# Spreading the attention reciprocals by transfers instead of by matrix products

### What is the reference?

```python
q = elu(xn @ Wq) + 1; k = elu(xn @ Wk) + 1; v = xn @ Wv; g = sigmoid(xn @ Wg + bg)
kv = einsum('bhnd,bhne->bhde', k, v)
z = 1.0 / clip(einsum('bhnd,bhd->bhn', q, k.sum(axis=-2)), 1e-06)
out = einsum('bhnd,bhde->bhne', q * SCALE, kv)
x = x + layernorm((out * z[..., None] * g) @ Wo)

x_prev = x2 shifted by one token             # x2 = layernorm(x)
xr = mu_r * x2 + (1.0 - mu_r) * x_prev       # xk likewise with mu_k
r = sigmoid(xr @ W_r.T); k_act = square(relu(xk @ W_k.T))
x = x + layernorm(r * (k_act @ W_v.T))
```

### What does the change do?

The denominators are formed with one row for each head in four groups of rows, one group for each 128 tokens, so one VectorE reciprocal of 128 columns serves a batch. The SyncE queue writes these rows to DRAM and reads them back with each head's row repeated on 64 rows, in eight transfers of two chunks for 64 rows. The transposes of den and zt, the products with the 0/1 matrix, and its table go. The gate takes the numerators from PSUM first and the reciprocals from SBUF second. In the feed-forward part r and v come out with tokens on the rows, so the transposes of `mix_t` go. The numerators of a batch are spread between the gate projections and the key projections, and the order of steps on all engines is changed with it.

```diff
@@ constants
-            for copy in range(2):
-                col = 2 * (j // 4) + s + 4 * copy
-                sel[DW * (j % 4) + col, h // 2, D * (h % 2):D * (h % 2) + D] = 1.0
-                denmask[D * s:D * s + D, j, col] = 1.0
+            denmask[D * s:D * s + D, j, head_of(j, s)] = 1.0
...
-        gbank = [ybank[n] for n in (0, 1, 3, 0, 1, 3, 1, 3)]
+        gbank = [(ybank[0], ybank[1], abank[1])[c % 3] for c in range(NC)]
...
-        den, z = sb("den", [P, T]), sb("z", [P, T], F32R)
-        zt = sb("zt", [P, NT, 4, DW], F32R)
+        den, recip = sb("den", [P, P]), sb("recip", [P, P])
+        z = sb("z", [P, NC, T])
+        z_all = nc.dram_tensor("z_all", (H, T), F32).ap()
@@ SyncE
+            def spread_z(b):
+                need(sp, recip_ready, b, 1, 1)
+                for t in range(NT):
+                    sp.dma_start(z_all[:, P * t:P * t + P], recip[DW * t:DW * t + H, :]).then_inc(z_out, 16)
+                need(sp, z_out, b, 16 * NT, 16 * NT)
+                for i in range(QUADS):
+                    for s in range(2):
+                        sp.dma_start(z[D * s:D * s + D, 2 * i:2 * i + 2, :],
+                                     z_all.rearrange("(c s) n -> s c n", s=2)[s:s + 1, 2 * i:2 * i + 2, :]
+                                     .to_broadcast([D, 2, T])).then_inc(z_in[i], 16)
             def body(b, par, two):
                 load_x(b + 1)
                 load_residual(b - 1, 1 - par)
+                spread_z(b)
                 if two:
                     store(b - 2)
@@ TensorE, denominators
-                need(pe, o_ready, b, NC, -1)
-                for half in range(2):
-                    for j in range(4):
-                        c = 4 * half + j
-                        mm = pe.matmul(ybank[2][DW * j:DW * j + DW, :], ksum_w[:, c, :], q[:, c, :],
-                                       start=half == 0, stop=half == 1, tile_position=(0, DW * j),
+                need(pe, gn_ready, b, NC, -1)
+                for c in range(NC):
+                    for t in range(NT):
+                        mm = pe.matmul(ybank[2][DW * t:DW * t + DW, 0:P], ksum_w[:, c, :], q[:, c, P * t:P * t + P],
+                                       start=c == 0, stop=c == NC - 1, tile_position=(0, DW * t),
                                        skip_group_check=True)
                 mm.then_inc(den_ready, 1)
-            def transpose_den(b):
...
-            def transpose_z(b):
...
-            def broadcast_z(b, c, banks):
...
@@ TensorE, feed-forward
+            def token_product(dst, n, src, tiles_of):
+                for t in tiles_of:
+                    mm = pe.matmul(dst[:, P * t:P * t + P], src[:, P * t:P * t + P], wm_t[:, n, :], start=True, stop=True)
+                return mm
             def tail_r(b):
                 need(pe, relu_ready, b, 1, 1)
-                pe.matmul(sbank[:, :], wm_t[:, 0, :], xr, start=True, stop=True).then_inc(mr_ready, 1)
+                token_product(sbank, 0, xr, range(NT)).then_inc(mr_ready, 1)
...
+                token_product(sbank, 2, k_act, range(NT)).then_inc(mv_ready, 1)
...
-            def tail_mix(b):
...
@@ TensorE, the steady body (add_ktx and tail steps left out)
-                transpose_den(b - 1)
+                project_g(b - 1, 1 - par, 1)
                 transpose_x(b)
+                numerators(b - 1, 0, ybank[2:4])
...
+                project_g(b - 1, 1 - par, 7)
+                numerators(b - 1, 1, ybank[2:4])
                 project_k(b, par, 0)
                 project_k(b, par, 1)
+                numerators(b - 1, 2, ybank[2:4])
                 project_k(b, par, 2)
                 project_k(b, par, 3)
+                numerators(b - 1, 3, (dbank, sbank), other=True)
@@ VectorE
             def reciprocals(b):
...
+                need(dve, den_out, b, 1, 1)
+                need(dve, z_out, b, 16 * NT, 0)
+                dve.reciprocal(recip[:, :], den[:, :]).then_inc(recip_ready, 1)
...
+            def gate_numerator(b, c, banks):
                 need(dve, th_ready, b, NC, c + 1)
+                need(dve, num_ready, b, QUADS, c // 2 + 1)
                 dve.scalar_tensor_tensor(th[:, c, :], th[:, c, :], 1.0, banks[c % 2][:, :],
+                                         ALU.add, ALU.mult).then_inc(gn_ready, 1)
+            def gate_z(b, c):
+                need(dve, gn_ready, b, NC, c + 1)
+                need(dve, z_in[c // 2], b, 32, 32)
+                dve.tensor_tensor(o[:, c, :], th[:, c, :], z[:, c, :], ALU.mult).then_inc(o_ready, 1)
```

More of the change, by code:

```diff
@@ L52, in constants @@
         for s in range(2):
-            h = head_of(j, s)
-            for copy in range(2):
-                col = 2 * (j // 4) + s + 4 * copy
-                sel[DW * (j % 4) + col, h // 2, D * (h % 2):D * (h % 2) + D] = 1.0
-                denmask[D * s:D * s + D, j, col] = 1.0
[L58 to L61, removed]
+            denmask[D * s:D * s + D, j, head_of(j, s)] = 1.0
+    last = np.zeros((1, H * KVW))
+    last[0] = np.tile([0.0] * D + [1.0] * (KVW - D), H)
+    out = np.zeros((P + 1, H * KVW))
+    out[0:P, 0:NC * DW] = denmask.reshape(P, -1)
+    out[P] = last
+    return np.ascontiguousarray(out.astype(np.float32))
 def sandwich(nc, x, Wq, Wk, Wv, Wg, bg, Wo, W_r, W_k, W_v, mu_r, mu_k, consts, fill, out):
@@ L170, in sandwich @@
         q_ready, ktx_ready, ktv_ready, kv_ready = sem("q_ready"), sem("ktx_ready"), sem("ktv_ready"), sem("kv_ready")
-        ksum_ready, den_ready, den_out, den_tr = sem("ksum_ready"), sem("den_ready"), sem("den_out"), sem("den_tr")
-        zt_step, zt_ready, z_tr = sem("zt_step"), sem("zt_ready"), sem("z_tr")
-        z_ready, num_ready, gz_ready, o_ready = sem("z_ready"), sem("num_ready"), sem("gz_ready"), sem("o_ready")
+        ksum_ready, den_ready, den_out = sem("ksum_ready"), sem("den_ready"), sem("den_out")
+        recip_ready, z_out, z_in = sem("recip_ready"), sem("z_out"), [sem(f"z_in{i}") for i in range(QUADS)]
+        num_ready, gn_ready, o_ready = sem("num_ready"), sem("gn_ready"), sem("o_ready")
         num_begun = sem("num_begun")
@@ L247, in _ @@
             load_x(1)
+            spread_z(0)
             body(1, 1, False)
@@ L255, in _ @@
             load_residual(B - 1, 1)
+            spread_z(B - 1)
             for h in range(2):
@@ L435, in numerators @@
-            def numerators(b, p, banks, spare=0):
+            def numerators(b, p, banks, other=False):
                 if p == 0:
                     need(pe, kv_ready, b, 2, 2)
[L438 to L442, removed]
+                    need(pe, q_ready, b, NC, NC)
+                    need(pe, den_out, b, 1, 1)
+                elif other:
+                    need(pe, x1_ready, b, NT, 0)
+                    need(pe, mix_ready, b, 1, -1)
+                    if isinstance(b, int) and b == 0:
+                        pe.wait_ge(wm_ready, 2)
+                elif isinstance(b, int) and b == B - 1:
+                    need(pe, th_ready, b, NC, 6)
+                    need(pe, gn_ready, b, NC, 2 * p - 2)
@@ L518, in end_r @@
                 pe.wait_ge(last["xr"], h + 1)
-                product_half(last_r[h], 0, xr, h, last["mr"])
+                token_product(last_r[h], 0, xr, range(NT)[tiles(h)]).then_inc(last["mr"], 1)
             def end_v(h):
@@ L526, in end_v @@
                     pe.wait_ge(last["xr"], 1)
[L527 to L534, removed]
+                token_product(last_v[h], 2, k_act, range(NT)[tiles(h)]).then_inc(last["mv"], 1)
             def first():
@@ L550, in first @@
                 project_k(0, 0, 6)
-                centre("g", 0)
+                project_k(0, 0, 7)
                 centre("g", 1)
-                project_k(0, 0, 7)
                 add_ktx(0, 0)
+                centre("v", 0)
                 add_ktx(0, 1)
+                project_q(0, 0, 0)
+                centre("v", 1)
+                project_q(0, 0, 1)
+                project_q(0, 0, 2)
                 add_ktx(0, 2)
-                project_q(0, 0, 0)
-                project_q(0, 0, 1)
+                project_q(0, 0, 3)
+                project_q(0, 0, 4)
                 add_ktx(0, 3)
                 add_ktx(0, 4)
[L561 to L564, removed]
                 add_ktx(0, 5)
+                transpose_wm()
+                project_q(0, 0, 5)
                 add_ktx(0, 6)
-                project_q(0, 0, 4)
-                project_q(0, 0, 5)
                 add_ktx(0, 7)
@@ L632, in body @@
                 ktv(b, 1)
-                numerators(b - 1, 3, ybank[2:4])
-                project_q(b, par, 6)
-                project_q(b, par, 7)
                 if two:
                     tail_v(b - 2)
+                project_q(b, par, 6)
+                project_out(b - 1, 2)
+                project_q(b, par, 7)
                 project_out(b - 1, 3)
                 project_out(b - 1, 4)
-                if two:
-                    tail_mix(b - 2)
                 project_out(b - 1, 5)
```

(176 more changed lines are left out.)

361 lines of the change are left out of this document (127 added, 234 removed).

### What did one profiled run look like?

How to read it: one execution, slowest core, us unless ns; L and a number is a source line. 1 busy time by engine, 2 the same in 40 slices (tenths; PEclk the granted TensorE clock), 3 DMA queues, 4 the chain that set the end, 5 groups by cost and what they waited for, 6 DMA issues and landing times.

```text
span 383.9 us, 6945 instructions
## 1 busy us (share of the span) xinstructions
PE 365.3 (95%) x1955; PEld 245.3 (64%) x1955; DVE 280.8 (73%) x708; ACT 271.8 (71%) x484; POOL 230.6 (60%) x252
## 2 busy tenths in 40 slices
PE   6999999999999999999999999999999999999963
PEld 4776766676566666676656776667656776674541
DVE  5786687389865888569865898658875886578665
ACT  6977975579576994588765995589756995649422
POOL 2563477545955667645865657656765676626843
PEclk9999999999999999999999999999999999999988
DMA  7600101000001100020000200020000100002001
GB/s 258 173 1 3 56 0 46 11 1 3 0 1 33 53 0 1 2 83 0 0 0 0 82 0 0 0 82 3 1 2 0 55 3 1 2 0 56 1 1 55
DMA packets 16509, 10.23 MB, mean 27 GB/s; under 512 B 2017, under 2 KB 15841, under 8 KB 16482
## 3 DMA queue, kind: packets, MB, share of 16 engines
q1 hardware_dynamic: 15808, 9.51, 8.4%
q10 hardware_dynamic: 674, 0.40, 0.3%
HBM read 7.81 MB, written 2.10 MB: 26 GB/s over the span
## 4 chain that ended last, share of the span: by engine, by line
PE 91%; DVE 5%; ACT 2%; issue 1%; POOL 1%; DVEq 0%; ACTq 0%; POOLq 0%
PE bank L266 21%; PE bank L268 19%; PE bank L267 19%; PE bank L451 8%; PE bank L272 5%; PE bank L411 4%; PE bank L433 4%; PE bank L374 2%; PE bank L482 2%; PE bank L491 2%; PE bank L486 2%; PE bank L290 1%; ACT e L832 1%; DVE k L1258 1%; PE bank L503 1%
## 5 line engine op out<-in xcount | busy, mean ns | idle before, releaser
L1694 POOL TENSOR_TENSOR k_lo<-k,k_hi 128x512 fp32r<-128x512 f32 x64 | 81.7, 1299 | 40.2 <-ACT k_hi L838 40.0
L1700 POOL TENSOR_TENSOR o_lo<-gate_out,o_hi 128x512 fp32r<-128x512 f32 x64 | 81.4, 1285 | 37.3 <-ACT o_hi L876 37.1
L846 ACT ACTIVATE e<-bank,minus 128x512 f32<-128x512 f32 x64 | 43.0, 682 | 36.0 <-PE bank L268 35.7
L266 PE MATMUL bank<-xt_hi,whi 128*128 128x512 f32 x128 | 57.5, 449 | 0.1
L1264 DVE SCALAR_TENSOR_TENSOR q<-e,bank 128x512 f32<-128x512 f32 x64 | 42.6, 682 | 19.7 <-ACT e L846 18.0
L857 ACT ACTIVATE gate_out<-bank,bias 128x512 f32<-128x512 f32 x64 | 43.8, 688 | 11.2 <-PE bank L268 10.9
L1258 DVE SCALAR_TENSOR_TENSOR k<-e,bank 128x512 f32<-128x512 f32 x64 | 42.4, 685 | 11.3 <-ACT e L832 8.8
L268 PE MATMUL bank<-xt_hi,wlo 128*128 128x512 f32 x128 | 50.6, 396 | 0.0
L267 PE MATMUL bank<-xt_lo,whi 128*128 128x512 f32 x128 | 50.5, 395 | 0.0
L1313 DVE TENSOR_TENSOR gate_out<-gate_out,bank 128x512 f32<-128x512 f32 x64 | 41.5, 679 | 10.5 <-PE bank L451 10.4
L876 ACT ACTIVATE o_hi<-gate_out 128x512 fp32r<-128x512 f32 x64 | 39.1, 627 | 9.2 <-DVE gate_out L1313 7.7
(11 more groups left out here) (139 smaller groups left out, 708.7 us busy)
## 6 DMA issues: line engine op xcount, KB each, us to landing
x_res<-in_L_attn_x_dram SPq DMA_DIRECT2D x8, 256.0 KB, 3.2
x_in<-in_L_attn_x_dram SPq DMA_DIRECT2D x7, 256.0 KB, 2.9
out_dram<-y_out SPq DMA_DIRECT2D x6, 256.0 KB, 2.4
cst<-in_consts_dram SPq DMA_DIRECT2D x1, 640.0 KB, 5.4
tail<-in_L_attn_Wk_dram SPq DMA_DIRECT2D x1, 512.0 KB, 5.1
tail<-in_L_attn_Wq_dram SPq DMA_DIRECT2D x1, 512.0 KB, 5.8
tail<-in_L_attn_Wg_dram SPq DMA_DIRECT2D x1, 512.0 KB, 6.9
tail<-in_L_attn_Wv_dram SPq DMA_DIRECT2D x1, 512.0 KB, 7.7
```

The costliest lines, as they stand in the source:

```text
L266: pe.matmul(dst, s_hi, m_hi, start=start, stop=False)
L846: act.activation(e[:, c % RING, :], ybank[c % 2][:, :], ACT.Exp, bias=minus1[:, 0:1]).then_inc(eq_ready, 1)
L1694: pool.tensor_tensor(k_lo[:, i % RING, :], k[:, i % RING, :], k_hi[:, i % RING, :].bitcast(F32), ALU.subtract).then_inc(klo_ready, 1)
L1700: pool.tensor_tensor(o_lo[:, c % RING, :], o[:, c, :], o_hi[:, c % RING, :].bitcast(F32), ALU.subtract).then_inc(olo_ready, 1)
```

### How long did it take before?

| what | value |
|---|---|
| time, median of 3 runs | 385.91 us (385.75 to 386.58) |
| the profiled execution, its own time | 385.74 us |
| its span in the trace | 383.9 us |
| PE busy | 365.3 us (95%) |
| DVE busy | 280.8 us (73%) |
| ACT busy | 271.8 us (71%) |
| POOL busy | 230.6 us (60%) |
| mean granted TensorE clock | 0.993 |

### What happened to the run time?

The kernel now needs 4.7% less time.

The changed kernel takes 368.13 us (median of 4 runs, 367.82 to 369.59) against 386.25 us for the kernel before on the same chip: ratio 0.9529, 95% interval 0.9486 to 0.9572, so about 18.1 us faster. The forecast was 357 us, with a range of 349 to 368: right in direction, 11 us too low, and just outside the range. The traced execution of the changed kernel is the slowest of its four, at 369.59 us, so differences of the two traces come out at 16.2 us and not 18.1.

The account below looks back on a forecast made before the run. TensorE was taken to bound the steady batches: 38.8 us removed, about 4 us added, net about 35, so 385.9 - 35 = 351 us; some 6 us given back made 357 us, range 349 to 368.

Parts of the forecast that it names:

- the price of the removed products: On TensorE: removed spread products 24.1 us plus 0.9 idle, den and zt transposes 4.8 each, mix_t 4.2; together 38.8 us.
- the 4 us added: On TensorE: extra weight changes for r and v in token rows and for short denominator products, estimated 4 us a run.
- the 6 us given back: Some 6 us lost to tighter waits between VectorE, ScalarE and TensorE and to the last batch's less hidden spread.
- TensorE bounds the kernel where the change acts, so removed work is worth its full length: Steady batches: TensorE busy 44.5 of 45 us, so removed work counts fully until another engine or new wait takes over.
- The spread should mostly hide: DRAM spread, eight 256 KB reads a batch, 3.2 us each, 26 us in sequence, should mostly hide behind TensorE work.
- The rival: VectorE blocks on a late quarter of the spread; TensorE idles 6 us in seven batches, 393 us; chance of slower 0.05.

### Why was the forecast right in direction and 11 us too low?

**The main cause of the gain.** The change takes 64 spread products (those that laid each head's reciprocal on its 64 rows) and three sets of transposes from TensorE, in an order that keeps TensorE busy through the whole batch. With 64 such products put back into the changed kernel the time rose by 13.8 us, to 381.9 us (by 12.9 us if the ratios to the kernel before are compared, since that run was made on another chip): that is 71 to 76% of the 18.1 us gained. The rest was not taken apart in the new order; in the old order r and v in token rows alone gave 1.4 us.

**The step that failed: the price of the removed products.** The forecast took the busy times of TensorE's rows, 24.1 us for the spread products with 0.9 us of idle, and 13.8 us for the transposes, 38.8 us in all. These are sums of durations, and durations of products that follow each other overlap: in the trace before, a spread product is 0.39 us long and the next one starts 0.22 us after it. Summed by start-to-start distances (from each product's start to the next one's, less TensorE's idle) the same work was 28.2 us, and the 64 products cost 13.8 us when put back, though their row read 21.8 us. The difference of 10.6 us between 38.8 and 28.2 is nearly the whole miss of 11.1: the forecast's own sum with the distances in it, 385.9 - 28.2 + 4 + 6, gives 367.7. That it closes so well is in part luck, since the forecast showed no working for the 4 us added and the 6 us given back. Such a sum over a run is not quite a price either: of the 18.9 us of the spread products, 64 times the median distance of 0.232 us makes 14.8, and the rest is longer distances, read here as short waits that the durations cover.

The Trainium skill's page "Perfetto Trace Analysis", section "Identifying the Most-Contended Engine", says that matmul busy time is no good measure of how close a kernel is to the peak, since products are pipelined. The trace agrees in that, with 0.39 us of duration for 0.22 us of spacing; the page says that they look smaller in the trace, and here each looks longer than it costs. "TensorE: Matmul & The Clock Gate", section "Back-to-back issue gap", gives about 216 ns for an isolated gap of 512 columns, and 131 ns as sustained. The 13.8 us for 64 are 0.216 us each, and a steady batch grew by 0.23 us for each, so the measurement sides with the first; no run here shows the second.

**"TensorE bounds the kernel where the change acts, so removed work is worth its full length": right in the new order, not in the old one.** With the spread products cut to an eighth of their columns in the kernel before, the time fell by only 2.3 us, and with VectorE's gating with the reciprocals cut to an eighth as well by 3.0. The key projections there took 12.0 us of a 44.0 us batch and still took 11.8 us with both cuts, while ScalarE was busy for 10.75 us of them, with exponentials and roundings in a fixed order and hardly a gap, and VectorE waited for the exponentials; that ScalarE holds this stretch is read from the trace and was not tried by itself. TensorE's busy share of 95% did not show this: durations of 0.4 us at a spacing of 0.23 can cover short waits. The new order fills the stretch differently:

| stretch of one steady batch, us | before | after |
|---|---|---|
| denominators to first key product | 8.1 | 10.0 |
| key projections | 12.0 | 11.6 |
| query projections and output, to the next denominators | 24.0 | 18.8 |

The key stretch nearly keeps its length, but where seven spread products stood it now holds one more group of numerators (1.0 us) and one more sum over keys (0.7 us). The stretch behind it is 5.2 us shorter: three groups of numerators, a sum over keys, a gate projection and the transposes of mix_t have left it. The other numerators and the gate projection now stand ahead of the keys, in the place of the transposes of den and zt. So the gain needs both: the products have to go, and the order has to put other TensorE work into the room. The forecast had the first alone and counted the reordering as a possible loss.

The windows of the changed kernel over its last two stretches show it filled:

```profile
166.00:177.60 11.60, 11.53 (x61) 7.30 (x57) 10.72 (x18) 10.31 (x20) 8.55 (x9) 1.00 0.96 225
177.60:196.40 18.80, 18.80 (x118) 15.02 (x120) 15.53 (x37) 14.82 (x26) 16.67 (x15) 1.00 0.00 0
```

**What the change adds to TensorE, 4 us in the forecast: right in size.** The feed-forward products grew by 4.7 us and the denominators by 0.3, by start-to-start sums. In a steady batch the two grew by 0.4 us; 1.8 us of the growth lie behind the last denominators, where TensorE's clock was low for part of the time.

**"The spread should mostly hide": right.** Its transfers land 5.6 us after issue (median), 7.6 us at most, where the forecast took 3.2, and VectorE waits for them three times, 2.2 us in all, of which 1.9 in the last batch. With the spread kept for the first batch only the kernel took 366.1 us, so it costs 2.1 us over the run. The rival, VectorE blocked on late quarters in every batch for 393 us, does not occur.

**The 6 us given back for tighter waits and the last batch's spread: right in size, not in kind.** By the sums above the change should gain 28.2 - 5.0 = 23.2 us; the two traces differ by 16.2 and the medians by 18.1, so 5 to 7 us were given back. They were not lost in the steady batches: from one batch's denominators to the next the five steady distances fell by 3.5 to 3.7 us each, 18.2 us together, and TensorE's idle there fell from 0.5 us a batch to 0.1. The first distance fell by 1.6 us and the last by 0.4, the stretch ahead of the first denominators grew by 1.9 us and that behind the last by 2.2. Ahead of the first denominators the clock plays a part: TensorE was granted 2.4 GHz from 6.7 us on in the trace before and from 9.5 us in the trace after; in the kernel before with r and v in token rows alone, which leaves the start as it was, it was from 9.2 us, and the first denominators came at 35.2 us instead of 34.0.

From the copy of the last denominators to the end the run takes 46.3 us, where it was 44.0, though 4.6 us of spread products and transposes are gone from it. TensorE's idle in it is 8.6 us instead of 6.2, the numerators take 0.9 us more, the feed-forward products 1.8. TensorE waited there 2.37 us for the first output chunk of the last batch:

```profile
334.02 0.77 PE L278 MATMUL bank<-o_hi,whi_o 128*128 128x512 f32 x1 [2.37 <-POOL o_lo L1635]
```

Its granted clock then stood at 1.2 GHz instead of 2.4 for part of the time; it did so again behind a window in which TensorE was busy for 1.28 of 5 us:

```profile
331.00:336.00 5.00, 2.63 (x11) 1.55 (x15) 3.72 (x6) 4.10 (x7) 3.39 (x3) 0.78 1.05 229
...
351.00:356.00 5.00, 1.28 (x6) 0.57 (x5) 3.06 (x13) 1.42 (x3) 1.81 (x4) 0.83 0.01 2
356.00:361.00 5.00, 4.95 (x18) 4.05 (x19) 2.01 (x5) 3.52 (x10) 1.27 (x1) 0.50 0.00 0
```

The third figure from the end is the granted clock as a share of 2.4 GHz. Leaving aside the last 4 us, the clock stood at the lower level for some 3 us of the end before and for some 10 us after. Leaving out the last batch's spread alone gave 367.2 us, and the wait for the first output chunk was still 1.70 us, so the spread is not the main reason for the longer end. What else is stays open and was not tried. The two ends are not cut at quite the same work: in the changed kernel one gate projection and the transposes of the attention result stand ahead of the last denominators, so its end has even less to do, and its last distance between denominators more.

### What carries over to other kernels?

Price a TensorE product by the usual distance from its start to the next start in a stretch without waits, not by its row's busy time; here the row of the 64 products put back read 21.8 us for a cost of 13.8. Before counting removed work as gained, look at each stretch for the engine that paces it, since here a stretch that ScalarE seems to pace nearly kept its length, and the gain came from moving other work into the room. A run with the removed work put back, as products whose results nobody uses, into the new order shows what it is worth there.

### What was not expected of the hardware?

The gate's second operation reads both operands from SBUF in the changed kernel and took 676 ns at least and 684 at the median, but up to 1833 ns, with a mean of 891. It stretches where a two-operand subtraction of GpSimd is already running: that holds for all 16 gates of more than 0.9 us, while gates that began ahead of the subtraction took 0.68 us and the subtraction up to 1.8. The timelines of VectorE and GpSimd in the changed kernel:

```profile
189.87 2.38 DVE L1251 TENSOR_TENSOR gate_out<-gate_out,z 128x512 f32<-128x512 f32 x2
```

```profile
190.37 1.33 POOL L1635 TENSOR_TENSOR o_lo<-gate_out,o_hi 128x512 fp32r<-128x512 f32 x1 [1.19 <-ACT o_hi L832]
```

The second of the two gates starts at about 190.5 us and ends at 192.25, behind the subtraction that began at 190.37. With the spread kept for the first batch only its mean is still 870 ns, so the transfers do not cause it. The Trainium skill's page "SBUF — State Buffer", section "SBUF: two separate sides", says that a VectorE operation with two SBUF inputs and a GpSimd operation that reads SBUF take a shared port in turn, each for its whole length; the trace agrees, with 1.8 us for a gate of 0.68. GpSimd's subtraction (`o_lo`) went from 1285 to 1423 ns in the mean. In the steady batches TensorE stayed busy in spite of it. For the last batch's eight subtractions, on which the output products wait, GpSimd took 11.9 us instead of 10.3; whether that lengthens the end of the run was not tried.
